# The causal mask of the attention scores: from a matmul to a ScalarE copy written one slot ahead

## What was changed

Before each unit's scores ScalarE copies `maskb` into the unit's score bank, one slot ahead, once the maximum of the unit two before has been taken; it does so ahead of that slot's exponential in its list. TensorE waits for that copy and accumulates the four heads onto it, with no first matmul of its own. Once, at the start, TensorE writes both banks with a matmul. The bf16 identity and its copy go.

```diff
-        identb = sb("identb", [P, P], BF16)
...
 # ScalarE, step, scores(s): ahead of the exponential
+                    g, u = shift_unit(n, i, s, S_LAG - 1)
+                    if g:
+
+                        if g.off == 0 and u < 2:
+                            wait(act, pe_full, 2)
+                        wait(act, v_mx, g.times(UNITS, u - 1))
+                        act.activation(bS[u % 2][:, :].rearrange("p (j t) -> p j t", j=4), maskb[:, :, :], ACT.Copy
+                                       ).then_inc(a_mask, 1)
...
 # TensorE, before the steps
+            for i in range(2):
+                pe.matmul(bS[i][:, :], trib[:, :], maskb[:, :, :], start=True, stop=True).then_inc(pe_full, 1)
...
 # TensorE, step
                         dst, b = bS[u % 2], u // QUADS
-                        wait(pe, v_mx, g.times(UNITS, u - 1))
-                        pe.matmul(dst[:, :], identb[:, :], maskb[:, :, :], start=True, stop=False)
+                        wait(pe, a_mask, g.times(UNITS, u + 1))
                         for j in range(4):
                             hh = (u % QUADS) * 4 + j
                             last = pe.matmul(dst[:, j * S:(j + 1) * S],
                                              qs[g.slot][0:KS_ROWS, hh, b * S:(b + 1) * S],
                                              ks[g.slot][0:KS_ROWS, hh, b * S:(b + 1) * S],
-                                             start=False, stop=(j == 3))
+                                             start=False, stop=(j == 3), skip_group_check=True)
                         last.then_inc(pe_S, 1)
...
 # VectorE, before the steps
-            dve.tensor_copy(identb[:, :], identf[:, :]).then_inc(v_cst, 1)
```

More of the change, by code:

```diff
@@ L231, in attention_phase @@
         g_set, g_cst, v_cst = sem("g_set"), sem("g_cst"), sem("v_cst")
-        v_xf, pe_id, v_idt, pe_w, a_wh, v_wl = (sem(n) for n in ("v_xf", "pe_id", "v_idt", "pe_w", "a_wh", "v_wl"))
+        v_xf, pe_id, v_idt, pe_w, a_wh, v_wl, pe_full = (
+            sem(n) for n in ("v_xf", "pe_id", "v_idt", "pe_w", "a_wh", "v_wl", "pe_full"))
         pe_bias, v_bias = sem("pe_bias"), sem("v_bias")
@@ L236, in attention_phase @@
             sem("pe_" + n) for n in ("T", "Q", "K", "V", "S", "mT", "C", "PV", "OT", "oT", "O", "x2T", "lg", "rk"))
-        a_xth, a_q1, a_q2, a_k1, a_k2, a_V, a_exp, a_nm, a_os, a_oth, a_x2t, a_ex = (
-            sem("a_" + n) for n in ("xth", "q1", "q2", "k1", "k2", "V", "exp", "nm", "os", "oth", "x2t", "ex"))
+        a_xth, a_q1, a_q2, a_k1, a_k2, a_V, a_exp, a_mask, a_nm, a_os, a_oth, a_x2t, a_ex = (
+            sem("a_" + n) for n in ("xth", "q1", "q2", "k1", "k2", "V", "exp", "mask", "nm", "os", "oth", "x2t", "ex"))
         v_st1, v_mv1, v_ve1, v_xn, v_xtl, v_qr, v_kr, v_mx, v_rec, v_on, v_otl = (
@@ L547, in _ @@
             pe.wait_ge(v_bias, 1)
-            pe.wait_ge(v_cst, 6)
+            pe.wait_ge(v_cst, 5)
             pe.wait_ge(v_ones, 1)
@@ L769, in _ @@
             dve.tensor_copy(biases[:, :], bC[0][:, 0:E * (FC + KC)]).then_inc(v_bias, 1)
-            dve.wait_ge(v_cst, 6)
+            dve.wait_ge(v_cst, 5)
             def step(n, i):
```

## The program it belongs to

```python
h = take(weight, x, axis=0)                     # x: 32 x 128 tokens, D = 256
X = layernorm(h)
q, k, v = (einsum('hkd,bsd->bhsk', w, X) for w in (q_w, k_w, v_w))   # 16 heads of 16
scores = einsum('bhqk,bhsk->bhqs', q, k) / sqrt(16)
scores = where(tril(ones((S, S))), scores, -inf)                     # S = 128
attn = softmax(scores)
h = h + einsum('hdv,bhsv->bsd', o_w, einsum('bhqs,bhsk->bhqk', attn, v))
h = h + moe(layernorm(h))
```

## Where the time went without the edit

| | |
|---|---|
| median of three runs | 696.42 us |
| the profiled execution | 695.02 us, span 693.2 us |
| PE busy | 581.3 us (84%) |
| DVE busy | 422.9 us (61%) |
| ACT busy | 343.6 us (50%) |
| POOL busy | 312.1 us (45%) |
| L777, maximum of a unit, DVE | x128, 86.5 us |
| L441, exponential of a unit, ACT | x128, 76.4 us |

### One profiled run, no edit

One profiled execution on the slowest core, in us unless ns is written; L12 is line 12 of the kernel. 1 busy time (PEld: TensorE's weight loads), 2 busy tenths in 40 slices (PEclk: granted clock), 3 DMA queues, 4 the chain that ended last, 5 costly groups with the idle time before them and its releaser, 6 DMA issues. The chain is left out here.

```text
span 693.2 us, 14233 instructions
## 1 busy us (share of the span) xinstructions
PE 581.3 (84%) x5179; PEld 513.5 (74%) x5234; DVE 422.9 (61%) x1090; ACT 343.6 (50%) x708; POOL 312.1 (45%) x381
## 2 busy tenths in 40 slices
PE   4588999899999999988731996979889797989992
PEld 4566777778888778765521996969879696979991
DVE  4366679888889898866434662636354362636531
ACT  2325555555555555545203854638374554737540
POOL 5447677655565566545324425070613316060303
PEclk8679999999999999999655898989989798999996
DMA  8967655565666567521121514050503205010100
GB/s 255 272 185 229 170 170 148 143 170 160 155 170 169 169 142 194 160 44 63 32 62 34 157 43 143 1 184 2 168 16 113 70 6 176 1 50 12 30 1 28
DMA packets 48850, 77.94 MB, mean 112 GB/s; under 512 B 10088, under 2 KB 40802, under 8 KB 45708
## 3 DMA queue, kind: packets, MB, share of 16 engines
q1 hardware_dynamic: 39308, 64.18, 32.0%
q0 software_dynamic: 8704, 12.70, 6.6%
q10 hardware_dynamic: 768, 0.13, 0.1%
HBM read 52.66 MB, written 26.38 MB: 114 GB/s over the span
## 5 line engine op out<-in xcount | busy, mean ns | idle before, releaser
L1023 POOL DMA_INDIRECT out_dram<-ys,idx_out x48 | 48.6, 1013 | 176.0 <-DVE ys L1217 164.7
L399 POOL TENSOR_SCALAR_AFFINE_SELECT pt<-pt 128x512 f32<-128x512 f32 x128 | 81.5, 637 | 86.4 <-ACT pt L441 84.6
L1230 DVE TENSOR_TENSOR hl<-gl,hh 128x324 fp32r<-128x324 f32 x128 | 63.4, 496 | 85.7 <-ACT hh L1064 56.2
L441 ACT ACTIVATE pt<-C 128x512 f32<-128x512 f32 x128 | 76.4, 597 | 71.4 <-PE C L603 68.6
L777 DVE TENSOR_REDUCE mx<-S 128x4 f32<-128x512 f32 x128 | 86.5, 679 | 7.0 <-PE S L589 4.6
L1141 PE MATMUL S<-xh,weh 128*128 128x324 f32 x128 | 46.3, 362 | 21.3 <-issue 13.3
L589 PE MATMUL S<-ks,qs 96*128 96x128 bf16 x512 | 51.4, 224 | 11.7 <-issue 6.3
L1000 POOL DMA_INDIRECT xs<-h_rows,idx_in x48 | 53.5, 1115 | 15.8 <-issue 14.0
L1064 ACT ACTIVATE hh<-gl 128x324 fp32r<-128x324 f32 x128 | 59.6, 473 | 0.0
L700 PE MATMUL PV<-pt,va 128*32 128x128 f32 x1024 | 54.8, 288 | 1.6 <-ACT os L448 0.8
L589 PEld LDWEIGHTS S<-ks,qs 96*128 96x128 bf16 x512 | 41.0, 100 | 16.3 <-issue 1.9
(11 more groups left out here) (157 smaller groups left out, 1776.1 us busy)
## 6 DMA issues: line engine op xcount, KB each, us to landing
w_raw<-in_L_ffn_W_dram SPq DMA_DIRECT2D x16, 1024.0 KB
qs<-q_parts SPq DMA_DIRECT2D x48, 256.0 KB
ks<-k_parts SPq DMA_DIRECT2D x48, 256.0 KB
q_parts<-qp SPq DMA_DIRECT2D x16, 384.0 KB, 2.5
k_parts<-kp SPq DMA_DIRECT2D x16, 384.0 KB
h_rows<-h SPq DMA_DIRECT2D x16, 260.0 KB
out_dram<-h SPq DMA_DIRECT2D x16, 256.0 KB
xs<-h_rows,idx_in POOLq DMA_INDIRECT x48
```

Source lines behind the costliest of these rows:

```text
L399: pool.affine_select(out=buf[:, :, :], in_=buf[:, :, :], compare_op=ALU.is_ge, fill=0.0, base=0, pattern=[[0, 4], [1, S]], channel_multipl ...
L441: act.activation(pt[u % 4][:, :, :], bC[u % 2][:, :].rearrange("p (j t) -> p j t", j=4), ACT.Exp, scale=SCALE).then_inc(a_exp, 1)
L1023: pool.indirect_dma_start(out=outf, out_offset=bass.IndirectOffsetOnAxis(ap=idx_out[:, j:j + 1], axis=0), in_=ys[j][:, :], in_offset=None, ...
L1230: dve.tensor_tensor(hl[:, f, cols], gl[u % 4][:, :], hh[:, f, cols].bitcast(F32), ALU.subtract).then_inc(v_hl, 1)
```

## A guess before measuring

TensorE was taken as tightest in attention, VectorE as the limit after the change. Gain of 1.8 us a turn less 1.2 to 1.5 lost left 0.3 to 0.6, 5 to 10 us over some 16 turns: 690 us, between 677 and 705.

## On the chip

The edit cost 0.89% of the run time.

The changed kernel is slower: 701.63 us against 693.91 us (medians of 26 runs each), ratio 1.0089 with a 95% interval of 1.0062 to 1.0117. The profiled execution took 707.61 us, span 705.8 us, a little above the median; a second profile of the same kernel, at 702.3 us, shows the same turn. A turn is one pass of the pipeline through its eight slots.

What follows compares the result with a forecast made beforehand.

Steps and rivals of the forecast that it cites:

- The gain: Attention phase, TensorE: one mask matmul of 0.23 us fewer per unit, 1.8 us a turn over some 16 turns.
- its idle 6 us in 50: Attention phase: VectorE's work stays and becomes the limit, so at best its idle time, 12% of some 260 us, is won.
- the 29 us of the masks: Attention phase, TensorE: time of the mask matmuls removed for 128 units, the most that can be won.
- one of two things that keep much of the 29 us back: Attention phase: VectorE's unchanged 43.97 of 50 us; the other was the mask copy waiting for an earlier unit's maximum.
- The loss: Attention phase, ScalarE: mask copy waits for a maximum with the exponential behind it; 1.2 to 1.5 us a turn lost.
- The late maximum that the forecast pointed at: Scores of 209.20, maximum only at 212.12: the exponential started at 211.67 would slip to 213.4, by 1.7 us.
- the copy fits into idle time in all other slots: Attention slots without the late maximum: the maximum is done in time and the copy fits ScalarE's idle time.
- The rival: Attention: maximum, copy, scores loop in half the slots, 0.6 us in 64, 38 against 29 us; slower by over 0.5%: 0.27.

## Looking back

### Why the prediction was wrong

**Outcome.** The forecast was 690 us and a gain; the kernel became 0.9% slower (693.91 to 701.63 us, ratio 1.0089, 1.0062 to 1.0117). The main cause: the mask copy stands at the head of ScalarE's list and waits there for VectorE's row maximum, and so holds up the exponential and the copies out of banks behind it. Copies into a buffer that nobody reads, at the same place and with the same wait, with the mask matmul gone, made 1.0152 of before (701.46 us); the same copies without that wait made 0.9941 (688.62 us). The one wait is 12.8 us. The changed kernel beside them took 701.90 us. That wait costs more than the mask matmul's removal brings in, some 9 us.

**The gain was mis-sized, and this is the step that failed.** A turn is one pass of the pipeline through eight slots, one for each unit; there are some 16. The forecast took a gain of 1.8 us a turn, all eight masks of 0.23 us. Taking the mask matmul away and putting nothing in its place gave 0.987 of before, some 9 us (0.9761 to 0.998, or 1 to 16 us). An undisturbed turn went from 18.26 to 17.62 us, a gain of 0.64 us and not 1.8. Six slots did shrink by 0.22 us, but in two slots TensorE then waits for VectorE: in the one with the Q projection, which needs `xtl`, a part of its operand that VectorE makes (a wait of 0.41 us), and in the one with the transposes of the second norm. These grew by 0.47 and 0.19 us. The forecast had seen VectorE at 43.97 of 50 us and allowed a gain up to its idle 6 us in 50; over 260 us that is 31 us, more than the 29 us of the masks, so this bound took nothing off the sum, although the forecast named it as one of two things that keep much of the 29 us back. Idle time is only won where it stands in front of the instruction that TensorE waits for. In many turns VectorE also waits for a store of slot numbers to a table; with the buffers of that store doubled and the mask matmul gone the ratio was 0.985 and the undisturbed turn still 17.6 us.

**The loss was near its size, and partly in its place.** The forecast took 1.2 to 1.5 us a turn, from one late maximum that holds up one exponential by 1.7 us. Measured: 17.62 to 18.50 us, 0.88 us in an undisturbed turn; with unread copies 0.14 of it is ScalarE's work and 0.74 its wait. With the disturbed turns the change stands 2.2 to 2.6% above the kernel without the mask (the two ratios come from different chips), 15 to 18 us, or about 1 us for each of 16 turns. The late maximum that the forecast pointed at, the one behind VectorE's normalisation, is the right one: ScalarE waited 0.63 us for it, and its exponential began 2.95 us after the first scores of its slot instead of 1.23, a slip of 1.7 us as forecast. TensorE then waited for `x2t`, the bank copy behind that exponential, in every turn (11 times in 200 us, 0.4 us at most in the change and 0.7 us with the unread copies). That the copy fits into idle time in all other slots was wrong. With TensorE waiting for it, two short slots grew, from 0.91 to 1.17 and from 1.02 to 1.55 us, as the copy queues there behind ScalarE's copies of the projections' operands.

**The rival** (maximum, copy and scores become one loop, 705 us) named the direction, and its time is nearer than the forecast; the stated range, which ends at its 705 us, holds the measured time for that reason only. But its loop is not what costs most in the change: without TensorE waiting for the copy the time was the same within 0.5 us, with each ratio known to some 0.8%. The loop costs when the copy is put behind the exponential: 1.0311 of before (688.93 against 671.68 us), with three of TensorE's short slots at 1.8 to 1.9 us.

**The forecast had no term for disturbed turns.** An undisturbed turn of the change is only 0.24 us longer than before, 4 us in 16 turns, and the two median times differ by 7.7 us. At least part of the rest is in turns with one of two disturbances. The first is VectorE's wait for the slot-number store. Waits of 1.09 and 1.11 us cost nothing before (turns of 18.25 and 18.27 us), and waits of 0.90 and 1.04 us came with turns of 19.26 and 19.27 us in the two profiles of the change, 0.8 us more than an undisturbed one: the slack was spent. The second is TensorE's clock. Between 100 and 300 us it was never granted at half before; in the change's trace it was twice, from 183.2 and from 220.7 us, each time after TensorE had waited for `x2t`; those turns took 19.4 us, 0.9 us more. The Trainium skill's page "TensorE: Matmul & The Clock Gate", section "What's actually happening", says that the lower level follows from how busy TensorE has lately been. The trace fits that in order, but most waits for `x2t` were not followed by it. The copies that waited without TensorE waiting for them had the most such turns (a granted clock of 0.93 to 0.96 in four stretches of 50 us). The wait's own 0.74 us a turn makes 11.8 us in 16 turns; how much of the 12.8 us is the clock's was not separated.

### What to carry to other kernels

Work moved off the busiest engine is worth what the next engine lets it be: leave it out altogether, with nothing in its place, and time that before building the replacement. Here that gain was some 9 us and not 29. When the work goes to an engine with idle time, ask what it must wait for and what stands behind it in that engine's list: 77 us of extra work on an engine that was half idle cost about 5 us, which is within the noise of the two ratios (0.987 and 0.9941), and one wait for a late result at the head of its list cost 13. And compare turns slot by slot, by the starts of one repeated instruction; means over 50 us had hidden both the slots that give back and the ones that wait.

### What the runs showed of the hardware

- ScalarE's copy of the mask into a full bank takes 603 ns, about as long as the exponential that reads one (588 ns), while TensorE works in other banks.
- To accumulate onto what ScalarE wrote, the change writes both banks once with a matmul. The Trainium skill's page "PSUM — Partial Sum Buffer", section "The four PSUM rules", says that ScalarE's writes neither set nor clear the bits by which a matmul accumulates or overwrites, which fits these two matmuls. In the trace they take 1.0 us together, from 13.7 us on; no run here leaves them out.
- A store of 128 words to the slot table, issued by GpSimd at 191.98 us, released VectorE only at 202.13 us in the kernel without the mask matmul, 3.46 us after VectorE began to wait, with the loads of `ks` and the stores of `h` issued around it. Why it took 10 us is not shown.
- The two `xn` normalisations of VectorE take 0.87 us together in one alignment with GpSimd's select and 1.16 us in the other, so the copies on ScalarE came with longer instructions on VectorE.
- The kernel before took 671.68 us on one chip and 693.54 us on another, so times are set against those of the kernel before on the same chip. In the profiles of the variants the expert phase took 294.8 and 297.2 us on the first chip and 324.4 to 328.5 us on the second, with a granted clock between 380 and 660 us of 0.98 and 0.95 against 0.90 and 0.91. Why the clock differs is not shown.
